# Spreading the expert masks over the partitions with TensorE instead of DMAs

## The chip, the cores and the metric

The kernel runs on one core of a Trainium2 chip. The metric is the time of one execution in microseconds (us) as the device measures it; lower is better. One launch computes the whole output.

## The reference, cut to what matters

The input x has shape (8, 1024, 256). An attention layer with a residual comes first. The second layer is the one that the change touches. Each of its 8192 tokens is routed to 2 of 8 experts, and two iterations update a state (z, v):

```
logits = gelu(x @ router_w1 + b) @ router_w2 + b
topk_p, topk_i = top_k(softmax(logits), 2)
for _ in range(2):
    ctx = concat([z, v])
    shared_ctrl = gelu(ctx @ shared_w1 + b) @ shared_w2 + b
    for each of the token's two experts e:
        h = gelu(ctx @ w1[e] + b1[e]);  ctrl = h @ w2[e] + b2[e]
    z, v = weighted mix of the steps that shared_ctrl and both ctrl give
    (damped by halt = sigmoid(gelu(z @ halt_w1 + b) @ halt_w2 + b))
```

A refining MLP, a residual and a layernorm follow.

## The kernel before, in words

The program has three parts: `attention`, then `mixture` (the routed layer), then `refine`. Every engine runs its own stream, and semaphores join them.

`mixture` works on 16 blocks of 512 tokens. A block has two iterations, and an iteration has four units of 128 tokens (t = 0 to 3). The two iterations of neighbouring blocks are interleaved: the groups of four units go (0,0), (1,0), (0,1), (2,0), (1,1) and so on, each as (block, iteration). While the units of a group run, the first layers of another group run beside them: beside (k,1) those of iteration 0 of block k+2 ("first"; beside (0,0) those of block 1), beside (k+1,0) those of iteration 1 of block k ("second"). There are 15 "first" groups.

Hidden units of all experts are computed for all tokens, five tiles of 128 rows (three full tiles of two experts, L1569 with i = 0 to 2; `EDGE`, with experts 0 and 7; `SHARED`). The choice is made on the hidden values: `pick` (L1426) multiplies them by 0/1 masks of shape 128 x 512 per tile, and a second layer of 3 slots per unit (L1614, L1615) follows. For each block 10 masks are needed, 2 choices (s) by 5 places. A mask row must hold, on each of the 128 partitions, whether a token's choice s is the expert to which that partition belongs.

How a block's masks are made before the change:

- `route(k)` on VectorE writes one-hot rows of the two choices, tokens on partitions.
- The job `MT` on TensorE transposes them (L1598) into a bank of PSUM: 8 partitions for each choice, 512 tokens along them. `mask_columns(k)` (L1410) copies them to SBUF as FP8.
- `spread_masks(k)` on the queue of SyncE writes both to a scratch tensor in DRAM (L1134), waits, and reads them back with 12 broadcasting DMAs (L1140 to L1146).
- `pick` for unit 0 of (k,0) waits for those 12 (L1418).

**Order.** TensorE's order is the list `order`, written by hand. After the three slots of unit t come the jobs that `fills` puts behind it; for a "first" group these are `first_layer(k)[t]` for t = 0, 1, 2, and behind unit 3 come the transposes of the next group. A job writes one of three banks of PSUM, in rotation (`bank`), so a job waits until the bank of the job three before it has been read (`bank_free`). ScalarE follows the same list: per unit three gates (L1259) and two softplus (L1268), which alternate with gelu and so cost two table loads per unit; behind them the reads of the jobs (`read_out`). VectorE follows a loop over units (L1502 to L1540): at t = 2 `integrate(n)` comes first and then `pick(n + 2)`, at the other t the other way round. `integrate` waits for the gates of its unit. `x_lower` (L1355) prepares the transposed inputs of the next first layer, and TensorE's L1560 waits for it.

GpSimd does the lower parts of the hidden values (L1188 to L1193) and small row work.

Of the kernel before, what the change touches and what calls it, by code (L numbers as in the profile page):

```python
# [17 lines left out]
P = 128  # L18
# [33 lines left out]
class Late:  # L52
# [5 lines left out]
    def __init__(self, nc, ctx):  # L58
# [21 lines left out]
        self.mu_col = sb("mu_col", [P, 2])  # L80
        self.share = sb("share", [P, 4])
        self.lower_no = sb("lower_no", [P, EXPERTS, EXPERTS])

# [31 lines left out]

    def loads(self, W, consts):

# [12 lines left out]
        for i, e in ((0, 0), (1, 7)):  # L130
            out.append((self.b1[64 * i:64 * i + 64, EDGE:EDGE + 1], W["expert_b1"][e].unsqueeze(1)))
            for r in (0, 64):
                out.append((self.raw_w2y[r:r + 64, i], W["expert_w2"][e]))
            out.append((self.raw_w2z[64 * i:64 * i + 64, i], W["expert_w2"][e]))
            for r in ((64, 96), (0, 32))[i]:
                out.append((self.raw_w2z[r:r + EXPERTS, i], W["expert_b2"]))
        out += [
            (self.b1[0:64, SHARED:SHARED + 1], W["shared_b1"].unsqueeze(1)),
# [21 lines left out]
def attention(nc, late, x_dram, consts_dram, w_dram, late_dram, x1_dram):  # L160
# [52 lines left out]
    with ExitStack() as ctx:  # L213
# [19 lines left out]
        assert end <= late.start + 4 * late.WIDTH  # L233
        x_in, xn_t, latent_t, rope_a, rope_b, kq_parts, q_rope_parts, cos, sin, w_latent, w_kr, w_qr, w_q, w_kv = early
        late_up = sb("late_up", [P, G3], F32R)
        w_o = sb("w_o", [P, 2, 2, D], F32R)
# [75 lines left out]
        x_first_rstd = sem("x_first_rstd")  # L312
        late_loads = late.loads(late_dram, consts_dram)

# [246 lines left out]
        def _(dve):  # L561
# [150 lines left out]
            def split_late(step):  # L712
# [6 lines left out]
                if step == 0:  # L719
                    dve.wait_ge(late_in, 16 * len(late_loads))  # L720
                    dve.tensor_scalar(late.halt_b2[:], late.halt_b2[:], 0.5, None, ALU.mult)
                    last = dve.tensor_copy(w2y[:], late.raw_w2y[:])
                else:
                    dve.wait_ge(late.split, step)
# [214 lines left out]
def mixture(nc, late, x1_dram, w_dram, xf_dram):  # L939
# [33 lines left out]
    def first_layer(k):  # L973
        return [[("RT", k, 0, 0), ("H", k, 0, SHARED), ("LG", k, 0, 0), ("H", k, 0, EDGE)],
                [("HT", k, 0, 0), ("H", k, 0, 0), ("H", k, 0, 1), ("MT", k, 0, 0)],
                [("H", k, 0, 2)]]

# [20 lines left out]
    def on_act(job):  # L998
        return job[0] in ("XT", "RT", "H", "LG", "HT")

    def on_dve(job):
        return job[0] in ("XT", "MT")

# [12 lines left out]
    with ExitStack() as ctx:  # L1016
# [11 lines left out]
        halt_w2, halt_b2, mu, mu_col, share = late.halt_w2, late.halt_b2, late.mu, late.mu_col, late.share  # L1028
        lower_no = late.lower_no

# [13 lines left out]
        masks = sb("masks", [P, MASKS, 2, 5, BLOCK], F8)  # L1044
        mask_cols = sb("mask_cols", [P, 2, BLOCK], F8)
        shid = sb("shid", [P, 2, 2, BLOCK], F32R)
# [27 lines left out]
        x_loaded = [sem(f"f_x_loaded{q}") for q in range(XS)]  # L1074
        masks_cleared = sem("f_masks_cleared")
        masks_written = sem("f_masks_written")
        masks_in = [sem(f"f_masks_in{q}") for q in range(MASKS)]
        MASK_DMAS = 12
        mask_dram = nc.dram_tensor("mask_scratch", (2, 2, EXPERTS, BLOCK), F8, kind="Internal").ap()
        xf_stored = late.xf_stored  # L1080
# [40 lines left out]
        @block.sync  # L1121
        def _(sp):
            for k in (2, 3, 1):
                if k == 1:
                    sp.wait_ge(late.x1_stored, 16 * BLOCKS)
                sp.dma_start(xs[:, k], blk_v[k]).then_inc(x_loaded[k], 16)
            def spread_masks(k):


                dve_took(sp, ("MT", k, 0, 0))  # L1130
                if k >= 2:
                    sp.wait_ge(masks_in[(k - 2) % MASKS], 16 * MASK_DMAS * ((k - 2) // MASKS + 1))
                for s in range(2):
                    sp.dma_start(mask_dram[k % 2, s], mask_cols[64 * s:64 * s + EXPERTS, k % 2]).then_inc(masks_written, 16)  # L1134
                sp.wait_ge(masks_written, 16 * 2 * (k + 1))
                into, done = masks[:, k % MASKS], masks_in[k % MASKS]
                for s, own, rows in ((0, 0, (64, 96)), (1, 7, (0, 32))):
                    chosen_dram = mask_dram[k % 2, s]
                    for h in range(2):
                        sp.dma_start(into[64 * h:64 * h + 64, s, 1:4],  # L1140
                                     chosen_dram[1 + h:7 + h:2].unsqueeze(0).to_broadcast([64, FULL, BLOCK])).then_inc(done, 16)
                    near, far = (0, 4) if s == 0 else (4, 0)
                    sp.dma_start(into[:, s, far], chosen_dram[own].partition_broadcast(P)).then_inc(done, 16)
                    sp.dma_start(into[64 * s:64 * s + 64, s, near], chosen_dram[own].partition_broadcast(64)).then_inc(done, 16)
                    for r in rows:
                        sp.dma_start(into[r:r + EXPERTS, s, near], chosen_dram).then_inc(done, 16)  # L1146

            sp.wait_ge(masks_cleared, 1)
            for k in range(2):
                spread_masks(k)  # L1150
            for k in range(BLOCKS):
                if k + 2 < BLOCKS:
                    spread_masks(k + 2)
                if k == BLOCKS - 1:
                    job_ready(sp, ("H", k, 1, FULL - 1))
                    for dst, src in refine_loads:
                        sp.dma_start(dst, src).then_inc(late.f_in, 16)
                    n = first_unit[k - 1, 1] + BT - 1
                    sp.wait_ge(upper_picked, 2 * n + 2)
                    sp.wait_ge(lower_picked, 2 * n + 2)  # L1160
                    for q in range(2):
                        sp.dma_start(late.xf[:, q], xf_v[q]).then_inc(late.xf_loaded[q], 16)
                sp.wait_ge(unit_done, first_unit[k, 1] + BT)
                sp.dma_start(xf_v[k], xs[:, k % XS]).then_inc(xf_stored[k % XS], 16)
                if k + XS < BLOCKS:
                    sp.wait_ge(xf_stored[k % XS], 16 * (k // XS + 1))
                    sp.dma_start(xs[:, k % XS], blk_v[k + XS]).then_inc(x_loaded[k % XS], 16)

        @block.gpsimd
        def _(pool):  # L1170
            pool.memset(one_gelu[:], 0.0)
            pool.memset(masks[:, :, 0, 0].bitcast(F32), 0.0)
            pool.memset(masks[:, :, 1, 4].bitcast(F32), 0.0).then_inc(masks_cleared, 1)
            pool.memset(half_neg[:], -0.5).then_inc(cleared, 1)
# [34 lines left out]
        def _(act):  # L1209
# [4 lines left out]
            def read_out(job):  # L1214
# [76 lines left out]
        def _(dve):  # L1291
# [112 lines left out]
            def mask_columns(k):  # L1404

                job = ("MT", k, 0, 0)
                job_ready(dve, job)
                if k >= 2:
# [84 lines left out]
            route(0)  # L1493
            mask_columns(0)
            x_normalize(1)
            expert_shares(0)
# [46 lines left out]
        def _(pe):  # L1543
# [21 lines left out]
            def run(job):  # L1565
# [401 lines left out]
```

## Time and profile before

| what | value |
|---|---|
| median of 3 runs | 2729.12 us (2727.29 to 2732.64) |
| time of the profiled execution | 2727.29 us |
| its span in the trace | 2725.5 us |
| TensorE matmul busy | 91% |
| VectorE busy | 82% |
| ScalarE busy | 69% |
| GpSimd busy | 23% |
| mean granted clock of TensorE | 0.956 of 2.4 GHz |
| `attention` / `mixture` / `refine` | up to 1019 us / 1019 to 2515 us / from 2515 us |

Rows of the timeline begin with the start in us from the beginning of the span and the duration in us. Then come engine (PE is TensorE, DVE VectorE, ACT ScalarE, POOL GpSimd), line, operation, what is written and read, the shapes and the number of instructions that the row merges. In brackets stand the engine's idle time just before and what ended it. A matmul's duration includes its latency: the next one starts before it ends. 1.0 of granted clock is 2.4 GHz and 0.5 is 1.2 GHz.

### The profile page before, as it was taken

To read this page: it belongs to the slowest core of one execution; us is meant where nothing else is said; L and a number is where in the kernel's file an instruction comes from. 1 tells how busy PE (TensorE), PEld (TensorE's weight loads), DVE (VectorE), ACT (ScalarE), POOL (GpSimd) and SP (SyncE) were. 2 spreads that over 40 slices of the span, in tenths; PEclk is the share of its full clock that TensorE was granted. 3 is DMA by queue.
4 is the path that set the end of the run, shared out by engine and by line. 5 is a ranking of instruction groups with operands and counts; after the bars stand their busy time and mean duration, and the time that the engine had idled before them with its cause. 6 is when DMAs were issued, how large, how long until landed. Compare 5 with 4: busy or idle time off the path is not lost. (4 is left out here: it accounts for less than half of the span.)

```text
span 2725.5 us, 42620 instructions
## 1 busy us (share of the span) xinstructions
PE 2485.6 (91%) x15864; PEld 1770.7 (65%) x15864; DVE 2222.9 (82%) x3849; ACT 1880.5 (69%) x2995; POOL 630.7 (23%) x426
## 2 busy tenths in 40 slices
PE   3799999999999968899999999999999999999997
PEld 2233333333333337788888888888888888888997
DVE  4588887888887778798999889888898889887555
ACT  1687777878778846667666666666667666665886
POOL 2113121221312212121212111112111211210676
PEclk8899999999999978999999999999999999999999
DMA  3652635536264611000000000000000000002442
GB/s 99 89 98 74 98 97 95 98 82 98 82 102 77 124 45 39 1 25 20 15 16 25 22 13 16 26 11 22 19 25 10 17 25 18 10 9 72 128 131 78
DMA packets 147327, 146.51 MB, mean 54 GB/s; under 512 B 19922, under 2 KB 127186, under 8 KB 147124
## 3 DMA queue, kind: packets, MB, share of 16 engines
q1 hardware_dynamic: 147124, 143.80, 23.5%
q8 instruction: 128, 2.10, 0.3%
q14 instruction: 75, 0.61, 0.1%
HBM read 97.22 MB, written 46.53 MB: 53 GB/s over the span
## 5 line engine op out<-in xcount | busy, mean ns | idle before, releaser
L539 ACT ACTIVATE probs<-psum_a 128x1024 f32<-128x1024 f32 (+3 forms) x768 | 599.7, 816 | 210.5 <-PE psum_a L896 207.4
L1615 PE MATMUL psum_f<-w,picked 128*128 128x256 f32 (+1 forms) x2304 | 703.0, 339 | 0.0
L1614 PE MATMUL psum_f<-w,picked 128*128 128x256 f32 x2304 | 613.6, 283 | 4.6 <-DVE picked L1426 4.6
L1615 PEld LDWEIGHTS psum_f<-w,picked 128*128 128x128 f32 x2304 | 435.8, 189 | 49.7
L1614 PEld LDWEIGHTS psum_f<-w,picked 128*128 128x128 f32 x2304 | 435.9, 189 | 5.0 <-DVE picked L1426 3.5
L896 PE MATMUL psum_a<-q_stack,k_stack 72*128 72x512 f16 (+3 forms) x1536 | 379.1, 337 | 38.3 <-DMA q_stack<-q_rope_scratch 18.3
L615 DVE TENSOR_SCALAR probs<-probs 128x2048 f32<-128x2048 f32 (+3 forms) x320 | 320.0, 1000 | 82.4 <-ACT probs L539 82.3
L911 PE MATMUL psum_a<-probs,v 128*17 128x512 f32 (+3 forms) x3072 | 334.1, 508 | 11.0 <-DVE attn L627 5.0
L1426 DVE TENSOR_TENSOR picked<-hid,masks 128x512 fp32r<-128x512 f32 x512 | 322.8, 689 | 24.7 <-POOL hid L1193 16.8
L896 PEld LDWEIGHTS psum_a<-q_stack,k_stack 72*128 72x128 f16 x1536 | 98.4, 99 | 369.9 <-ACT probs L539 209.9
L1259 ACT ACTIVATE gates<-psum_f 128x256 f32<-128x256 f32 (+1 forms) x384 | 184.6, 486 | 219.2 <-PE psum_f L1615 179.8
L1560 PE MATMUL psum_f<-ctx_t,w 128*128 128x512 f32 x480 | 208.1, 433 | 49.1 <-DVE ctx_t L1355 48.2
L611 DVE SCALAR_TENSOR_TENSOR probs<-probs,tri 128x512 f32<-128x512 f32 x256 | 192.1, 750 | 70.6 <-ACT probs L539 69.2
L1193 POOL TENSOR_TENSOR hid<-gel,hid 128x512 fp32r<-128x512 f32 x96 | 155.4, 1619 | 342.8 <-ACT hid L1250 341.0
L1188 POOL TENSOR_TENSOR hid<-gel,hid 64x512 fp32r<-64x512 f32 x32 | 47.6, 1488 | 719.6 <-ACT hid L1248 719.6
L1561 PE MATMUL psum_f<-ctx_t,w 128*128 128x512 f32 x480 | 200.0, 417 | 0.0
L1562 PE MATMUL psum_f<-ctx_t,w 128*128 128x512 f32 x480 | 199.9, 417 | 0.0
L1268 ACT ACTIVATE soft_b<-psum_f 128x512 f32<-128x512 f32 (+1 forms) x256 | 124.2, 491 | 104.7 <-PE psum_f L1615 103.3
L1281 ACT ACT_TABLE_LOAD x128 | 164.2, 1283 | 2.3
L1268 ACT ACT_TABLE_LOAD x128 | 164.2, 1283 | 2.3
L1243 ACT ACTIVATE gel<-psum_f,b 128x512 f32<-128x512 f32 x128 | 88.1, 688 | 97.3 <-PE psum_f L1562 94.6
L1560 PEld LDWEIGHTS psum_f<-ctx_t,w 128*128 128x128 f32 x480 | 97.5, 203 | 76.1 <-DVE ctx_t L1355 53.7
(295 smaller groups left out, 5171.2 us busy)
## 6 DMA issues: line engine op xcount, KB each, us to landing
heads_scratch<-kq_parts SPq DMA_DIRECT2D x64, 256.0 KB
k_stack<-heads_scratch SPq DMA_DIRECT2D x96, 128.0 KB
q_stack<-heads_scratch SPq DMA_DIRECT2D x96, 128.0 KB
x_in<-x_dram SPq DMA_DIRECT2D x8, 1024.0 KB, 5.2
x_res<-x_dram SPq DMA_DIRECT2D x16, 512.0 KB, 6.0
xs<-x_scratch SPq DMA_DIRECT2D x16, 512.0 KB, 3.9
xf_scratch<-xs SPq DMA_DIRECT2D x16, 512.0 KB, 2.9
xf<-xf_scratch SPq DMA_DIRECT2D x16, 512.0 KB, 6.3
```

Source lines behind the costliest of these rows:

```text
L539: act.activation(probs[:, s % PROB_SETS, 2 * u:2 * u + 2, q0:512], psum[:, 2 * u:2 * u + 2, q0:512], ACT.Exp, scale=exp_scale).then_inc(ex ...
L611: last = dve.scalar_tensor_tensor(out=pr[:, :, q0:q0 + 128], in0=pr[:, :, q0:q0 + 128], scalar=exp_lo, in1=tri[:], op0=ALU.max, op1=ALU.min)
L615: last = dve.tensor_scalar(pr[:, :, w0:512], pr[:, :, w0:512], exp_lo, exp_hi, ALU.max, ALU.min)
L896: last = pe.matmul(psum[:, n, q0:512], k_stack[:, h, 128 * j:128 * j + 128], q_stack[:, h, 512 * c + q0:512 * c + 512], start=True, stop=True)
L911: last = pe.matmul(psum[32 * u:32 * u + dh + 1, ACC_BANK + gci % 2, q0:512], v[:, b % 2, j, 4 * g + u, :], probs[:, s % PROB_SETS, u, q0:5 ...
L1268: act.activation(soft_b[:, n % 2, slots], src.rearrange("p (s n) -> p s n", n=D), ACT.Softplus).then_inc(b_read, 1)
L1426: dve.tensor_tensor(picked[:, n % 2, s, part], hid[:, hid_set(k, it), part, first:first + 4, tile_of(t)].bitcast(F32), masks[:, k % MASKS, ...
L1560: pe.matmul(out, w[:, 0, c, cols], x_hi, start=(c == 0), stop=False)
L1561: pe.matmul(out, w[:, 0, c, cols], x_lo, start=False, stop=False)
L1562: last = pe.matmul(out, w[:, 1, c, cols], x_hi, start=False, stop=(c == chunks - 1))
L1614: pe.matmul(soft_out, x, cols[:, 1], start=start, stop=stop)
L1615: return pe.matmul(gate_out, x, cols[:, 2] if it == 0 else cols[:, 0::2], start=start, stop=stop)
```

## The change

The DRAM scratch and all 14 DMAs per block go away. Instead a constant `spread_w` (5 places by 128 columns for each choice, one per destination partition, BF16) is multiplied with the 8 rows of transposed one-hots: each of ten jobs `SP` is one matmul with 8 rows and 512 columns whose result is a whole mask in PSUM. ScalarE copies the even ones and VectorE the odd ones to SBUF as FP8. The jobs go through the same three banks. SP 0 stands behind `MT` (after unit 1 of a "first" group), the other nine behind unit 2, two of them ahead of the first-layer job `H` 2 and seven behind it. VectorE takes the odd ones in a new step `spread_rows`, ahead of `integrate` at t = 2. `mask_cols` becomes BF16 with one buffer, and GpSimd's clearing of the mask tiles goes. The constant is loaded with the late weights during `attention` (two more DMAs) and cast by two copies on VectorE.

```diff
@@ Late.loads
+            out.append((tmp[64 * i:64 * i + EXPERTS, 0:5 * P].rearrange("p (i n) -> p i n", i=5), consts["spread"][i]))
@@ split_late, step 0
                     dve.tensor_scalar(late.halt_b2[:], late.halt_b2[:], 0.5, None, ALU.mult)
+                    for r in (0, 64):
+                        dve.tensor_copy(late.spread_w[r:r + EXPERTS], late_raw[r:r + EXPERTS].rearrange("p (i n) -> p i n", i=5))
                     last = dve.tensor_copy(w2y[:], late.raw_w2y[:])
@@ first_layer
         return [[("RT", k, 0, 0), ("H", k, 0, SHARED), ("LG", k, 0, 0), ("H", k, 0, EDGE)],
-                [("HT", k, 0, 0), ("H", k, 0, 0), ("H", k, 0, 1), ("MT", k, 0, 0)],
-                [("H", k, 0, 2)]]
+                [("HT", k, 0, 0), ("H", k, 0, 0), ("H", k, 0, 1), ("MT", k, 0, 0), ("SP", k, 0, 0)],
+                [("SP", k, 0, 1), ("SP", k, 0, 3), ("H", k, 0, 2)] + [("SP", k, 0, i) for i in (5, 2, 7, 4, 9, 6, 8)]]
@@ mixture, buffers
-        mask_cols = sb("mask_cols", [P, 2, BLOCK], F8)
+        mask_cols = sb("mask_cols", [P, BLOCK], BF16)
@@ sync: spread_masks and its calls
-                for s in range(2):
-                    sp.dma_start(mask_dram[k % 2, s], mask_cols[64 * s:64 * s + EXPERTS, k % 2]).then_inc(masks_written, 16)
-                sp.wait_ge(masks_written, 16 * 2 * (k + 1))
...
@@ gpsimd
-            pool.memset(masks[:, :, 0, 0].bitcast(F32), 0.0)
-            pool.memset(masks[:, :, 1, 4].bitcast(F32), 0.0).then_inc(masks_cleared, 1)
@@ scalar, read_out
+                if kind == "SP":
+                    s, place = divmod(i, 5)
+                    act.activation(masks[:, k % MASKS, s, place], src, ACT.Copy, saturate=False).then_inc(act_read, 1)
@@ vector
-                if k >= 2:
-                    dve.wait_ge(masks_written, 16 * 2 * (k - 1))
-                dve.tensor_copy(mask_cols[:, k % 2], bank(job), saturate=False).then_inc(dve_read, 1)
+                if k > 0:
+                    job_ready(dve, ("SP", k - 1, 0, 9))
+                dve.tensor_copy(mask_cols[:], bank(job)).then_inc(dve_read, 1)
+
+            def spread_rows(k, places):
+                for i in places:
+                    job = ("SP", k, 0, i)
+                    job_ready(dve, job)
+                    s, place = divmod(i, 5)
+                    dve.tensor_copy(masks[:, k % MASKS, s, place], bank(job), saturate=False).then_inc(dve_read, 1)
@@ vector, pick
-                    if it == 0:
-                        dve.wait_ge(masks_in[k % MASKS], 16 * MASK_DMAS * (k // MASKS + 1))
+                    act_took(dve, ("SP", k, 0, 8))
+                    dve_took(dve, ("SP", k, 0, 9))
@@ vector, ahead of the loop and in it
             mask_columns(0)
+            spread_rows(0, (1, 3, 5, 7, 9))
...
+                if t == 2 and kind == "first":
+                    spread_rows(k, (1, 3, 5, 7, 9))
                 if t == 2:
                     integrate(n)
@@ tensor, run
+                if kind == "SP":
+                    s, place = divmod(i, 5)
+                    dve_took(pe, ("MT", k, 0, 0))
+                    bank_free(job)
+                    last = pe.matmul(bank(job), spread_w[64 * s:64 * s + EXPERTS, place, :], mask_cols[64 * s:64 * s + EXPERTS, :],
+                                     start=True, stop=True)
```

## Rows read from the trace of the kernel before

**Rows 1.** The page: busy us (share of the span) and instructions of each engine.

```profile
PE 2485.6 (91%) x15864; PEld 1770.7 (65%) x15864; DVE 2222.9 (82%) x3849; ACT 1880.5 (69%) x2995; POOL 630.7 (23%) x426
```

**Rows 2.** Waits of PE, 1050 to 2500 us: total, times, longest.

```profile
PE psum_f L1560 <- DVE ctx_t L1355: 48.2, 13, 3.7
PE psum_f L1582 <- DVE ctx_t L1355: 5.8, 2, 3.4
```

**Rows 3.** Waits of DVE, 1000 to 2500 us: the masks' DMAs.

```profile
DVE picked L1426 <- DMA masks<-mask_scratch: 1.9, 1, 1.9
```

**Rows 4.** Stretches from each of the 13 PE waits to `H` 2: us, busy, PEclk.

```profile
1203.79:1266.91 63.12, 62.86 (x361) 54.54 (x361) 57.00 (x90) 41.60 (x69) 14.12 (x9) 0.97 0.04 11
1295.12:1356.67 61.55, 61.30 (x361) 53.38 (x361) 57.84 (x90) 41.61 (x69) 13.90 (x9) 1.00 0.04 12
...
1567.47:1631.57 64.10, 63.84 (x361) 55.22 (x361) 57.01 (x90) 41.61 (x69) 13.55 (x9) 0.96 0.04 10
...
sum 826.77, PE 823.43 PEld 713.54 DVE 742.07 ACT 540.83 POOL 179.30; mean PE 63.34 PEld 54.89 DVE 57.08 ACT 41.60 POOL 13.79
```

**Rows 5.** Timeline of one block, from `H` 2 behind unit 2.

```profile
1539.25 0.40 PE L1560 MATMUL psum_f<-ctx_t,w 128*128 128x512 f32 x1
1540.66 0.28 PE L1614 MATMUL psum_f<-ws,shid 128*128 128x256 f32 x1
...
1567.47 0.79 PE L1560 MATMUL psum_f<-ctx_t,w 128*128 128x512 f32 x1 [3.71 <-DVE ctx_t L1355]
...
1541.26 0.58 ACT L1259 ACTIVATE gates<-psum_f 128x512 f32<-128x512 f32 x1
...
1542.31 0.69 ACT L1250 ACTIVATE hid<-psum_f,b 128x512 fp32r<-128x512 f32 x1
...
1541.98 0.96 DVE L1455 SCALAR_TENSOR_TENSOR soft_b<-soft_b,xs 128x768 f32<-128x768 f32 x1 [2.73 <-ACT gates L1259]
...
1543.84 1.95 DVE L1457 TENSOR_TENSOR terms<-terms,soft_b 128x768 f32<-128x768 f32 x1
...
1566.73 1.28 DVE L1355 SCALAR_TENSOR_TENSOR ctx_t<-psum_f,ctx_t 128x512 fp32r<-128x512 f32 x2
...
1543.08 1.90 POOL L1193 TENSOR_TENSOR hid<-gel,hid 128x512 fp32r<-128x512 f32 x1 [9.21 <-ACT hid L1250]
```

**Rows 6.** Timeline of the same block, at its `MT`.

```profile
1530.38 0.60 PE L1598 MATMUL psum_f<-ident,onehot 128*128 128x128 f32 x4
1530.74 0.37 PE L1614 MATMUL psum_f<-ws,shid 128*128 128x256 f32 x1
...
1531.02 0.69 DVE L1410 CAST mask_cols<-psum_f 128x512 fp8e4<-128x512 f32 x1 [0.87 <-PE psum_f L1598]
...
1530.60 3.27 POOL L1193 TENSOR_TENSOR hid<-gel,hid 128x512 fp32r<-128x512 f32 x2 [6.18 <-ACT hid L1250]
```

**Rows 7.** Durations, ns min/median/max: copies out of PSUM, a 512-column matmul, a cast.

```profile
L1410 DVE CAST mask_cols<-psum_f x16: 680/692/692, 1037.9 to 2360.8; 128x512 fp8e4<-128x512 f32 x16
...
L1220 ACT ACTIVATE ctx_t<-psum_f x96: 588/597/608, 1020.6 to 2431.6; 128x512 fp32r<-128x512 f32 x96
...
L1560 PE MATMUL psum_f<-ctx_t,w x390: 390/396/796, 1198.5 to 2369.8; 128*128 128x512 f32 x195
...
L733 DVE CAST late_up<-raw_w2z x2: 550/553/556, 967.2 to 967.8; 8x768 fp32r<-8x768 f32 x2
```

**Rows 8.** Timeline where `mixture` starts, in its first group, and near its end.

```profile
1044.43 1.97 PE L1582 MATMUL psum_f<-ident,xs 128*128 128x128 f32 x8 [7.19 <-DVE xs L1348]
...
1072.72 0.60 PE L1598 MATMUL psum_f<-ident,onehot 128*128 128x128 f32 x4
...
1078.86 0.39 PE L1560 MATMUL psum_f<-ctx_t,w 128*128 128x512 f32 x1
...
1074.83 0.68 DVE L1410 CAST mask_cols<-psum_f 128x512 fp8e4<-128x512 f32 x1
...
1081.63 0.96 DVE L1447 TENSOR_TENSOR terms<-soft_b,coef 128x768 f32<-128x768 f32 x1
...
2430.92 0.66 PE L1582 MATMUL psum_f<-ident,vs 128*128 128x128 f32 x4 [2.38 <-DVE ctx_t L1355]
```

More of the change, by code:

```diff
@@ L81, in __init__ @@
         self.share = sb("share", [P, 4])
+        self.spread_w = sb("spread_w", [P, 5, P], BF16)
         self.lower_no = sb("lower_no", [P, EXPERTS, EXPERTS])
@@ L114, in refine_loads, with loads @@
         return out + [(self.bf1[:, m:m + 1], W["refine_b1"][P * m:P * m + P].unsqueeze(1)) for m in range(MC)]
-    def loads(self, W, consts):
+    def loads(self, W, consts, tmp):
         out = []
@@ L234, in attention @@
         x_in, xn_t, latent_t, rope_a, rope_b, kq_parts, q_rope_parts, cos, sin, w_latent, w_kr, w_qr, w_q, w_kv = early
+        late_raw = sb("late_raw", [P, 5 * P])
         late_up = sb("late_up", [P, G3], F32R)
@@ L312, in attention @@
         x_first_rstd = sem("x_first_rstd")
-        late_loads = late.loads(late_dram, consts_dram)
+        late_loads = late.loads(late_dram, consts_dram, late_raw)
         block = ctx.enter_context(nc.Block())
@@ L998, in on_act @@
     def on_act(job):
-        return job[0] in ("XT", "RT", "H", "LG", "HT")
+        return job[0] in ("XT", "RT", "H", "LG", "HT") or job[0] == "SP" and job[3] % 2 == 0
     def on_dve(job):
-        return job[0] in ("XT", "MT")
+        return job[0] in ("XT", "MT") or job[0] == "SP" and job[3] % 2 == 1
     act_value = {job: n + 1 for n, job in enumerate([job for job in jobs if on_act(job)])}
@@ L1028, in mixture @@
         halt_w2, halt_b2, mu, mu_col, share = late.halt_w2, late.halt_b2, late.mu, late.mu_col, late.share
-        lower_no = late.lower_no
+        spread_w, lower_no = late.spread_w, late.lower_no
         assert nc.sbuf_base <= late.rows
@@ L1074, in mixture @@
         x_loaded = [sem(f"f_x_loaded{q}") for q in range(XS)]
[L1075 to L1079, printed above, removed]
         xf_stored = late.xf_stored
@@ L1126, in _ @@
                 sp.dma_start(xs[:, k], blk_v[k]).then_inc(x_loaded[k], 16)
-            def spread_masks(k):
-                dve_took(sp, ("MT", k, 0, 0))
-                if k >= 2:
-                    sp.wait_ge(masks_in[(k - 2) % MASKS], 16 * MASK_DMAS * ((k - 2) // MASKS + 1))
-                for s in range(2):
-                    sp.dma_start(mask_dram[k % 2, s], mask_cols[64 * s:64 * s + EXPERTS, k % 2]).then_inc(masks_written, 16)
-                sp.wait_ge(masks_written, 16 * 2 * (k + 1))
[L1136 to L1150, printed above, removed]
             for k in range(BLOCKS):
-                if k + 2 < BLOCKS:
-                    spread_masks(k + 2)
                 if k == BLOCKS - 1:
@@ L1407, in mask_columns @@
                 job_ready(dve, job)
-                if k >= 2:
-                    dve.wait_ge(masks_written, 16 * 2 * (k - 1))
-                dve.tensor_copy(mask_cols[:, k % 2], bank(job), saturate=False).then_inc(dve_read, 1)
+                if k > 0:
[7 more added lines that the diff above has]
+                    dve.tensor_copy(masks[:, k % MASKS, s, place], bank(job), saturate=False).then_inc(dve_read, 1)
             def pick(n):
@@ L1945 @@
     cos, sin = rope_tables()
+    spread = np.zeros((2, EXPERTS, 5, P), np.float32)
+    for e in range(1, 7):
+        spread[:, e, (e + 1) // 2, HIDDEN * ((e - 1) % 2):HIDDEN * ((e - 1) % 2) + HIDDEN] = 1.0
+    for e in range(EXPERTS):
+        spread[0, e, 0, [64 + e, 96 + e]] = 1.0
+        spread[1, e, 4, [e, 32 + e]] = 1.0
+    spread[0, 0, 0, 0:64] = spread[0, 0, 4] = 1.0
+    spread[1, 7, 4, 64:128] = spread[1, 7, 0] = 1.0
     consts = {"ident": given("ident", np.eye(P, dtype=np.float32)), "cos": given("cos", cos), "sin": given("sin", sin),
-              "lower_no": given("lower_no", np.tril(np.ones((EXPERTS, EXPERTS), np.float32), -1))}
+              "spread": given("spread", spread), "lower_no": given("lower_no", np.tril(np.ones((EXPERTS, EXPERTS), np.float32), -1))}
     x = given("x", np.asarray(inputs["L0_attn_x"]).reshape(TOKENS, D))
```

## The prediction

> **What bounds the kernel now.** I read the page first: TensorE is busy 91% of the span and VectorE 82% [rows 1]. With two engines that full, shares don't decide, so I went to TensorE's waits in `mixture`. Nearly all its idle time there is one wait, 13 times 3.7 us, for VectorE's `x_lower` [rows 2], once per block. The wait for the masks' DMAs, which the change removes, occurs once, with 1.9 us [rows 3]: the DMAs are hidden in all blocks but the first.
>
> Next I laid out one block as a loop. T0 is the moment when TensorE has issued unit 2 and starts `H` 2 (1539.25). ScalarE finishes unit 2's gates and at 1541.98, T0 + 2.73, VectorE starts `integrate`. From there the timeline shows no idle time on VectorE until `x_lower` at 1566.73, and its second copy releases TensorE at 1567.47, T0 + 28.22 [rows 5]. TensorE had nothing to do for 3.71 us by then, so it had arrived at T0 + 24.5. From 1567.47 to the next T0 TensorE is busy without a real gap: 61.55 to 64.1 us in the 13 stretches [rows 4]. So the loop is VectorE from T0 + 2.73 to T0 + 28.22, then TensorE back to T0. Time added on those two legs counts fully; time added to TensorE between T0 and the wait is free up to 3.7 us.
>
> The stretches differ because of the clock. Behind the 3.71 us of idleness TensorE ran at 0.5, that is 1.2 GHz, in 12 of 13 cases (its matmul lasted 0.79 at 1567.47 [rows 5]); after one such wait, at 1295.12, the clock stayed at 1.00 and the stretch took 61.55 [rows 4]. The other twelve are longer by what the slow clock costs, 1.5 to 2.5 us. Together: 826.77 - 13 x 61.55 = 26.6 us that a shorter wait could give back. A wait of 2.38 us at 2430.92 was followed by a 128-column transpose group of 0.66 [rows 8], about as long as the unthrottled group at 1530.38 (0.60) [rows 6], so an idle time of that length did not lower the clock.
>
> **What goes.** The 14 DMAs per block left SyncE's queue alone most of the time; its wait for masks hid behind other work. Removing them and the two memsets is worth nothing except at the start.
>
> **The cost at `MT`.** Today unit 2's first matmul starts at 1530.74, and `mask_cols` is cast at 1531.02 for 0.69 [rows 6]. SP 0 must wait for that cast: 1531.02 + 0.69 + 0.05 = 1531.76. It is one 512-column matmul, priced by its issue interval: the six of `H` 2 take 1540.66 - 1539.25 = 1.41 [rows 5], 0.235 each. I take the same for 8 rows. Unit 2 then starts at 1532.0: +1.3 us, on TensorE's leg. Bounds: 0.8 (the matmul hidden) to 1.6 (switching types costs as much again). Behind the waiting matmul stands all of unit 2, and behind that ScalarE's gates and `integrate`.
>
> **The cost behind unit 2.** Times from T0. Prices: 0.60 to 0.69 per copy of 128x512 out of PSUM on either engine [rows 7], 0.60 between starts; a matmul's result is ready about 0.40 after its start [rows 7].
>
> - SP 1 and SP 3 go at 0 and 0.23, `H` 2 from 0.47 to 1.9, SP 5 and SP 2 until 2.35.
> - SP 7 needs the bank of `H` 2, which ScalarE reads only after the gates: it ended at 1542.31 + 0.69 = T0 + 3.75 [rows 5]. SP 7 issues at 3.8 and SP 4 at 4.0.
> - SP 9 needs ScalarE's copy of SP 2 (3.65 to 4.25): 4.3. SP 6 needs VectorE's copy of SP 7 (4.25 to 4.93): 5.0. SP 8 needs ScalarE's copy of SP 4: 5.2. TensorE goes on at 5.45 instead of 1.41: +4.05, in the free part.
> - VectorE copies SP 9 from 4.85 to 5.5 and only then begins `integrate`, at 5.5 instead of 2.73: +2.8 on its leg. It was idle before, so the earlier copies cost nothing. Bounds: 0.6 (five copies back to back from 0.3: 3.35) to 4.0 (each hand-over 0.2 longer).
>
> One thing comes back. L1457 took 1.95 where the timeline has 0.96 for the same shape at L1455, and GpSimd ran L1193 beside it, 1543.08 for 1.90 [rows 5]. That GpSimd work starts at T0 + 3.83 still and will lie beside copies out of PSUM. Such a copy kept 0.69 at 1531.02 beside a GpSimd run of 1530.60 to 1533.87 [rows 6]. So VectorE gets 1.0 back: +1.8 net, with bounds -0.4 to 4.0.
>
> The Trainium skill (GPSIMD Engine Reference, the table of specifications) says that GpSimd shares its SBUF interfaces with VectorE and collides with instructions that have two SBUF inputs or use both ports. By that rule the copies are spared, as at 1531.02; without it the 1.0 would stay and the sum would be 13 us more.
>
> **What the wait becomes.** TensorE arrives at T0 + 24.5 + 4.05 = 28.55, VectorE's inputs are ready at 28.22 + 1.8 = 30.0. The wait shrinks from 3.71 to about 1.45 us, below the 2.38 after which the clock stayed up. So I expect all 26.6 us of slow clock to vanish.
>
> **The other places.** The two casts in `attention`, 8x640, are near L733's 0.55 [rows 7], 0.48 each, on a VectorE that is full until the end of `attention`: +0.9 (0 to 1.1). At the start, `H` 2's turn and hence GpSimd's row work and `x_normalize` come later by about 2.7, of which the DMA wait gives 1.9 back: +0.8 (0 to 3; TensorE stands 7.19 us there anyway for VectorE [rows 8]). In the first group VectorE casts `mask_cols` only at 1074.83, so SP 0 holds TensorE from 1073.1 to 1075.8: T0 moves from 1078.86 to 1081.6, VectorE, which began `integrate` at 1081.63 [rows 8], begins at T0 + 5.5 = 1087.1, and with 1.0 back this is +4.5 (2 to 6). The last "first" group has no such wait behind it, so its 4.05 on TensorE counts (1.6 to 4.5).
>
> **The sum.** 13 x 1.8 = 23.4; 14 x 1.3 = 18.2 (the second to the fifteenth group); -26.6; + 4.5 + 4.05 + 0.8 + 0.9 = 10.25. Total +25.2 us. The profiled execution took 2727.29; that makes 2752.5. The median of the runs shown lies 1.8 above it, partly spread, so I take 2753, 0.9% slower.
>
> **The rivals.**
>
> *The clock falls while the masks are spread.* Between T0 + 2.35 and 5.45 TensorE only issues single matmuls of 8 rows between waits. If that lowers the clock behind it, unit 3 runs slow and costs TensorE up to the 2.5 us of [rows 4], of which 1.45 are covered: between 1.05 and 2.5 per block (VectorE's own waits for unit 3 may follow), 1.8 taken, and 2.5 in the last group. 2753 + 13 x 1.8 + 2.5 = 2779. Against it: nothing in the trace with gaps this short was followed by slow matmuls. The Trainium skill (TensorE: Matmul & The Clock Gate, "A second HAM failure mode: psum-queue depth-cycling") describes just that: waiting briefly for banks between groups of matmuls lets the clock swing between its levels. By it the time would be 2779; no row here has such a case. 0.14.
>
> *The slow clock stays.* If the wait shrinks less, say because TensorE leaves the spreading soon, or an idle second elsewhere counts too, the 26.6 don't come back: 2753 + 26.6 = 2780. For it: 3.7 us did it in 12 of 13 cases. 0.12.
>
> *Faster: the spreading fits into VectorE's old idle time.* The place is the start of `integrate`, and the price is its delay. VectorE waits 2.73 there anyway, and five copies need 3.0. If TensorE is never held by a bank, the delay is 0.6 and not 2.8, the leg gets 0.4 shorter, and the first and last groups cost 2.3 and 2.9: 13 x (-0.4) + 18.2 - 26.6 + 5.2 + 1.7 = -6.7, 2721. It becomes faster where the delay falls under 2.8 - 25/13 = 0.9. Against it stands ScalarE's reading of `H` 2, not over before T0 + 3.75. 0.11.
>
> *No measurable change.* Delays between those two, 1.0 to 1.7, with the clock recovered, or the change adding only what the clock gives back: 2729. 0.09.
>
> **How the numbers follow.** The forecast has 0.54. A measurement of this kernel can tell about 0.2%, 5.5 us. Slower: 0.54 + 0.14 + 0.12 = 0.80; same 0.09; faster 0.11. The range reaches from 2731, which leaves out the faster case and most of the unchanged one, to 2780, the two dear ones. The forecast's own range, with 13 x 0.8 us either way for the delay and a little for the rest, is 2740 to 2765.
>
> **What would show it.** In the profile after: `integrate` at t = 2 preceded by five casts, its start at T0 + 5.5; L1457 at 0.96 there; unit 2 starting 1.3 us later behind `MT`; TensorE's wait for L1355 at about 1.5 us and the clock at 1.00 behind it; stretches as in [rows 4] of 62.9 us; no table load more on ScalarE (its copies come behind gelu, as L1220 does). I am wrong if the clock row shows 0.5 behind the spreading, if the 3.7 us wait is still there, or if SP 7 doesn't wait for ScalarE.

## The result and the profile after

| | median, us | lowest to highest | runs |
|---|---|---|---|
| before | 2730.88 | 2727.29 to 2737.08 | 4 |
| after | 2782.86 | 2780.39 to 2785.09 | 4 |

The ratio is 1.0186, with a 95% interval of 1.017 to 1.0203: 1.9% slower. The forecast was 2753 with a range up to 2780, so the sign was right and the time lies outside the range. The span grew from 2725.5 to 2779.7 us, by 54.2, where the forecast's sum had 25.2.

The page of the kernel after, busy us and instructions of each engine, answers to [rows 1]:

```profile
PE 2544.2 (92%) x16024; PEld 1787.8 (64%) x16024; DVE 2272.2 (82%) x3931; ACT 1929.6 (69%) x3075; POOL 621.5 (22%) x424
```

The 160 matmuls and 160 copies are there (VectorE's 82 more are 80 casts of masks and two of `spread_w`). The mean granted clock is 0.955 after 0.956 before: the slow clock did not go away. TensorE's waits in `mixture` after the change, 1050 to 2560 us, answer to [rows 2]:

```profile
PE psum_f L1589 <- ACT hid L1225: 19.0, 15, 1.3
PE psum_f L1589 <- DVE mask_cols L1385: 13.3, 15, 2.3
PE psum_f L1546 <- DVE ctx_t L1330: 8.0, 13, 0.6
...
PE psum_f L1589 <- DVE masks L1393: 6.2, 16, 0.4
```

The old wait for `x_lower` (now L1330, waited for by L1546) shrank from 3.7 to 0.6. Three new ones stand at the spreading, L1589: for the cast of `mask_cols`, for ScalarE's read of `H` 2, and for VectorE's copies. The timeline of a block of the kernel after shows them in place. It answers to [rows 5, 6]; here T0 is 1567.58:

```profile
1557.26 0.60 PE L1584 MATMUL psum_f<-ident,onehot 128*128 128x128 f32 x4
1557.90 0.69 DVE L1385 CAST mask_cols<-psum_f 128x512 bf16<-128x512 f32 x1 [0.89 <-PE psum_f L1584]
1558.64 0.39 PE L1589 MATMUL psum_f<-mask_cols,spread_w 8*128 8x512 bf16 x1 [0.79 <-DVE mask_cols L1385]
...
1567.58 0.60 PE L1589 MATMUL psum_f<-mask_cols,spread_w 8*128 8x512 bf16 x2
1568.07 1.29 DVE L1393 CAST masks<-psum_f 128x512 fp8e4<-128x512 f32 x2 [1.98 <-PE psum_f L1589]
...
1571.30 1.28 POOL L1165 TENSOR_TENSOR hid<-gel,hid 128x512 fp32r<-128x512 f32 x1 [10.58 <-ACT hid L1225]
1571.37 0.86 PE L1589 MATMUL psum_f<-mask_cols,spread_w 8*128 8x512 bf16 x3 [1.28 <-ACT hid L1225]
1571.78 1.29 DVE L1393 CAST masks<-psum_f 128x512 fp8e4<-128x512 f32 x2 [0.96 <-PE psum_f L1589]
1572.61 0.94 PE L1589 MATMUL psum_f<-mask_cols,spread_w 8*128 8x512 bf16 x2 [0.39 <-DVE masks L1393]
1572.98 0.95 DVE L1438 SCALAR_TENSOR_TENSOR soft_b<-soft_b,xs 128x768 f32<-128x768 f32 x1
1573.49 0.58 PE L1606 MATMUL psum_f<-ws,shid 128*128 128x256 f32 x1
1573.87 0.63 PE L1607 MATMUL psum_f<-ws,shid 128*128 128x512 f32 x1
...
1574.83 0.96 DVE L1440 TENSOR_TENSOR terms<-terms,soft_b 128x768 f32<-128x768 f32 x1
...
1587.84 1.29 DVE L1330 SCALAR_TENSOR_TENSOR ctx_t<-psum_f,ctx_t 128x512 fp32r<-128x512 f32 x2 [1.61 <-ACT ctx_t L1192]
```

`integrate` starts at 1572.98, T0 + 5.40 (forecast 5.5), and L1440 behind it has its short duration, 0.96. But unit 3 starts at T0 + 5.91 (forecast 5.45) with matmuls of 512 columns that last 0.63 where an unthrottled one has 0.40: the clock is at half speed. VectorE has a new idle time too: it waits 1.61 us at L1330 (1587.84) for ScalarE's copy of what TensorE transposed behind unit 3. Before, there was none in that leg. The same block by stretches, each row with length, busy times and then PEclk: T0 to the wait, the slow part of it, and the wait to the next T0 (answers to [rows 4]):

```profile
1567.58:1600.03 32.45, 30.17 (x183) 25.49 (x182) 27.36 (x51) 22.21 (x38) 2.67 (x2) 0.89 0.09 29
1573.49:1579.20 5.71, 5.71 (x19) 4.93 (x19) 5.53 (x9) 1.36 (x3) 0.00 (x0) 0.50 0.00 0
1600.03:1663.01 62.98, 61.94 (x361) 53.38 (x362) 57.80 (x90) 42.52 (x71) 13.87 (x9) 1.00 0.01 3
```

Such a slow stretch, some 10 to 20 matmuls, stands behind the spreading in the first "first" group and in all 14 others; before, none stood there. Behind the wait for `x_lower` the clock is 1.00 in 13 of 13. The clock's loss moved from one place to the other.

The stretches are of two lengths. The first five of the 12 periods have the longer one, as in the block shown, and take 95.3 to 95.5 us; the other seven have a stretch about half as long and take 93.9.

Where the 54.2 us are, by the first and last of the 13 waits for `x_lower` (1203.79 and 2305.15 before, 1218.38 and 2352.66 after):

| part | forecast | measured |
|---|---|---|
| up to the first wait | +9.3 | +14.6 |
| 12 periods, 91.78 us before, 94.52 after | +13.0 | +32.9 |
| last wait to the end | +3.0 | +6.6 |

### The profile page after: what moved, and what is told of

The parts are those of the page before. It is cut to its first block and busy times, and to the rows that moved or that the text cites. A ratio compares the mean times of both kernels' runs of the same rounds, so it can differ in the third digit from the quotient of the medians.

```text
span 2779.7 us, 43055 instructions
## 1 busy us (share of the span) xinstructions
PE 2544.2 (92%) x16024; PEld 1787.8 (64%) x16024; DVE 2272.2 (82%) x3931; ACT 1929.6 (69%) x3075; POOL 621.5 (22%) x424
## 5 line engine op out<-in xcount | busy, mean ns | idle before, releaser
L1607 PE MATMUL psum_f<-w,picked 128*128 128x256 f32 (+1 forms) x2304 | 721.4, 346 | 0.0
L1606 PE MATMUL psum_f<-w,picked 128*128 128x256 f32 x2304 | 623.7, 288 | 1.2 <-DVE picked L1409 1.2
L1607 PEld LDWEIGHTS psum_f<-w,picked 128*128 128x128 f32 x2304 | 446.9, 194 | 53.4
L1606 PEld LDWEIGHTS psum_f<-w,picked 128*128 128x128 f32 x2304 | 447.3, 194 | 1.4 <-DVE picked L1409 1.4
L1409 DVE TENSOR_TENSOR picked<-hid,masks 128x512 fp32r<-128x512 f32 x512 | 335.3, 715 | 13.1 <-PE psum_f L1607 10.0
L1165 POOL TENSOR_TENSOR hid<-gel,hid 128x512 fp32r<-128x512 f32 x96 | 141.9, 1479 | 366.3 <-ACT hid L1225 364.1
L1546 PE MATMUL psum_f<-ctx_t,w 128*128 128x512 f32 x480 | 198.5, 414 | 9.1 <-DVE ctx_t L1330 8.0
L1548 PE MATMUL psum_f<-ctx_t,w 128*128 128x512 f32 x480 | 190.2, 396 | 0.0
L1547 PE MATMUL psum_f<-ctx_t,w 128*128 128x512 f32 x480 | 190.1, 396 | 0.0
L916 PEld LDWEIGHTS psum_a<-probs,v 128*17 128x17 f32 x3072 | 51.4, 96 | 138.1 <-issue 92.1
```

Of the source, the lines that this page charges most:

```text
L916: last = pe.matmul(psum[32 * u:32 * u + dh + 1, ACC_BANK + gci % 2, q0:512], v[:, b % 2, j, 4 * g + u, :], probs[:, s % PROB_SETS, u, q0:5 ...
L1409: dve.tensor_tensor(picked[:, n % 2, s, part], hid[:, hid_set(k, it), part, first:first + 4, tile_of(t)].bitcast(F32), masks[:, k % MASKS, ...
L1546: pe.matmul(out, w[:, 0, c, cols], x_hi, start=(c == 0), stop=False)
L1547: pe.matmul(out, w[:, 0, c, cols], x_lo, start=False, stop=False)
L1548: last = pe.matmul(out, w[:, 1, c, cols], x_hi, start=False, stop=(c == chunks - 1))
L1606: pe.matmul(soft_out, x, cols[:, 1], start=start, stop=stop)
```

## The experiments

Twelve kernels ran. Each time is a median with its ratio to the kernel before on the same chip and the 95% interval. A filler is a matmul whose result nothing reads. "Falls" counts the places with slow matmuls behind them: of the 13 waits for `x_lower` in kernels made from before, of the 14 spreadings behind the first group in kernels made from after.

**Was the slow clock of before worth 26.6 us?** Twelve fillers stand ahead of the first layer that waits for `x_lower`, in the kernel before:

```
if it == 1 and job[3] == SHARED and 0 < k < BLOCKS - 2:
    dve_took(pe, ("XT", k, it, 0))
    bank_free(job)
    for _ in range(12):
        pe.matmul(bank(job), w1[:, 0, 0, 0:P], ctx_t[:, 0, 0], start=True, stop=True)
```

Three kinds: FP32R over 128 rows, BF16 over 128 rows, and BF16 over the first 8 rows of the same BF16 operands.

> The kernel before, with twelve more matmuls of 128 rows and 512 columns (2.8 us, results overwritten) ahead of SHARED of iteration 1, so that TensorE's wait of 3.71 us becomes one of about 0.9. Theory A (idle time ahead of the wait lowers the clock, and that alone costs 26.6 us over 12 of 13 stretches): every stretch from that wait to H 2 takes 61.55 us, the time is 2731 - 27 = 2704. Rival (the slow matmuls have another cause, such as the work that VectorE has just written being read): the time stays at 2731 and 0.5 still stands behind the wait.

> The control of the 8-row one: the same twelve BF16 matmuls with 128 rows. Both theories: 2704 if the rows decide; if the type (BF16 against the kernel's FP32R) decides, 2731 as with 8 rows.

> The same twelve matmuls ahead of the kernel before's wait, but BF16 and with 8 rows, as the SP jobs of the change have. Theory A1 (a matmul of 8 rows does not keep the clock up, which is why the clock falls behind the spreading of the change though TensorE is idle for only 1.3 us at a time there): the clock still falls behind most waits, time 2731, or within 5 of it. Theory A2 (any matmul counts, and the short waits themselves lower the clock): as with the full ones, 2704.

FP32R: 2703.28 us, 0.9896 (0.9882 to 0.9911), 0 falls. BF16 over 128 rows: 2704.13, 0.9896 (0.9881 to 0.9911), 0 falls. BF16 over 8 rows: 2711.46, 0.9929 (0.9914 to 0.9943), 7 falls. TensorE's waits for `x_lower` are short in the first and the last kind:

```profile
PE psum_f L1565 <- DVE ctx_t L1355: 11.7, 13, 0.9
```

```profile
PE psum_f L1569 <- DVE ctx_t L1359: 6.7, 10, 0.8
```

So the price of the old slow clock was nearly as forecast, 28 us measured against 26.6, and a period with the clock held takes 89.76 us. And TensorE's idle time is not all that counts: with the same number of matmuls and columns, and waits no longer, those over 8 rows left the clock to fall in half of the blocks.

**How short must the wait be?** The same with 4 and with 8 FP32R fillers.

> The kernel before with four instead of twelve full fillers ahead of its wait, which leaves a wait of 2.8 us. If only an idle time near 3.7 us lowers the clock, the gain is that of twelve: 2704. If waits of 2.8 lower it in part of the blocks: between 2704 and 2731.

> The kernel before with eight full fillers ahead of its wait, which leaves a wait of 1.85 us; with four it was 2.75 us and the clock fell in 8 of 13 blocks, with twelve 0.90 us and it fell in none. If the fall needs a long idle time: none of 13, 2704. If it gets rarer step by step: 1 to 5 of 13, 2706 to 2711.

Four: 2713.33, 0.9929 (0.9912 to 0.9945); eight: 2713.40, 0.9934 (0.9917 to 0.995). The waits in the two, four fillers first:

```profile
PE psum_f L1565 <- DVE ctx_t L1355: 35.8, 13, 2.8
```

```profile
PE psum_f L1565 <- DVE ctx_t L1355: 23.7, 13, 1.8
```

The clock fell in 8 of 13 blocks behind 2.8 us and in 7 of 13 behind 1.8 us. Neither gets back all of the 28 us. The inference in the prediction, from one wait of 2.38 us with the clock up behind it, was not safe. Nor does the length of the wait decide alone. With eight fillers all 13 waits last 1.81 to 1.83 us, and the clock fell behind the first and the second and then behind every other one. What sets this pattern is not known here, so such a count is no probability, and 7 against 8 says nothing.

**Is it the clock behind the spreading that costs the missing time?** The kernel after with nine full fillers in the spreading's idle times. They write a bank that holds gates, so they first wait until ScalarE has read it (`gate_read`):

```
+ fillers = {7: 6, 6: 2, 8: 1}.get(i, 0) if k > 0 else 0
+ if fillers:
+     pe.wait_ge(gate_read, SLOTS * (first_unit[(k - 2, 1) if k > 1 else (0, 0)] + 2) + 1)
+ for _ in range(fillers):
+     pe.matmul(psum[:, AG_BANK, :], w1[:, 0, 0, 0:P], ctx_t[:, 0, 0], start=True, stop=True)
  bank_free(job)
```

> The changed kernel, with 9 more full matmuls of 512 columns in the gaps of the spreading (six ahead of SP 7, two ahead of SP 6, one ahead of SP 8, results overwritten). Theory A (the clock falls behind the spreading and that makes up the miss of 30 us): the clock stays at 1.00 behind it in 14 of 14 groups, unit 3 runs at full speed, and the time is the 2753 forecast, plus at most 0.3 us per block where a filler delays an SP job, so 2753 to 2758. Rival (VectorE's hand-overs and its later waits cost it, whatever the clock): 2783 as before, or above by the fillers.

2764.41 us, 1.0114 (1.0097 to 1.0131): 18.5 below the kernel after. The timeline of TensorE in this kernel, behind its T0 at 1561.50:

```profile
1563.94 1.67 PE L1592 MATMUL psum_f<-ctx_t,w 128*128 128x512 f32 x6
...
1567.81 0.39 PE L1611 MATMUL psum_f<-ws,shid 128*128 128x256 f32 x1
1568.03 0.39 PE L1612 MATMUL psum_f<-ws,shid 128*128 128x512 f32 x1
```

Unit 3 starts later here (T0 + 6.31 against 5.91), but its matmuls last 0.39 and the clock is 1.00, 0 falls of 14. T0 to the wait took 30.15 us where the forecast had 30.0, and the wait to the next T0 63.05:

```profile
1561.50:1591.65 30.15, 29.50 (x191) 24.67 (x191) 27.18 (x51) 22.36 (x38) 2.68 (x2) 1.00 0.10 32
1591.65:1654.70 63.05, 62.01 (x362) 53.41 (x363) 57.81 (x90) 42.54 (x71) 13.84 (x9) 1.00 0.01 3
```

The period is 93.1 us (forecast 92.9; 94.5 in the kernel after). With the clock held, the steady part of the forecast holds within 0.3 us per block, and these 0.3 are the fillers' own: `integrate` starts at T0 + 5.67 here, at 5.40 in the kernel after. The whole is still above the 2758 expected, by what the start and the end cost beyond the forecast (below).

VectorE's waits, 1200 to 2360 us, show by which way the slow clock cost time. The first two rows are of the kernel after, the last is of the kernel with fillers:

```profile
DVE ctx_t L1330 <- ACT ctx_t L1192: 18.2, 25, 1.6
DVE picked L1409 <- PE psum_f L1607: 3.6, 5, 0.8
```

```profile
DVE ctx_t L1330 <- ACT ctx_t L1192: 2.7, 12, 0.2
```

The slow unit 3 delays the transposes behind it and ScalarE's copies of them, and VectorE stands still for these in the very leg that bounds the block: from the start of `integrate` to the release of TensorE it took about 27.0 or 25.5 us in the kernel after (long and short slow stretch) and 24.48 with fillers. Twelve waits of 0.2 us or so stand in both kernels, outside that leg.

**Idle time, or rows?** The same nine fillers in the same places, but 8-row BF16 matmuls on SP's own operands:

```
- pe.matmul(psum[:, AG_BANK, :], w1[:, 0, 0, 0:P], ctx_t[:, 0, 0], ...)
+ pe.matmul(psum[:, AG_BANK, :], spread_w[64 * s:64 * s + EXPERTS, place, :],
+           mask_cols[64 * s:64 * s + EXPERTS, :], ...)
```

> The kernel after with the same nine fillers in the same places as in the run with fillers, but each an 8-row BF16 matmul on SP's own operands in place of a 128-row FP32R one; count and columns are the same. If only idle time lowers the clock, it holds as with the full fillers: 2764. If matmuls over 8 rows don't keep it up, slow stretches come back in most of the groups: 2775 to 2783.

2790.09 us, 1.0214 (1.0199 to 1.0229), 7 us above the kernel after. The timeline of TensorE in this kernel, T0 at 1569.53:

```profile
1571.65 0.39 PE L1594 MATMUL psum_f<-mask_cols,spread_w 8*128 8x512 bf16 x2
1571.88 1.45 PE L1592 MATMUL psum_f<-mask_cols,spread_w 8*128 8x512 bf16 x6
1573.23 1.06 PE L1594 MATMUL psum_f<-mask_cols,spread_w 8*128 8x512 bf16 x3
1574.09 1.06 PE L1592 MATMUL psum_f<-mask_cols,spread_w 8*128 8x512 bf16 x2
1574.94 0.63 PE L1594 MATMUL psum_f<-mask_cols,spread_w 8*128 8x512 bf16 x1
...
1576.74 0.63 PE L1612 MATMUL psum_f<-ws,shid 128*128 128x512 f32 x1
```

No row of it has an idle time in brackets, and yet from 1574.09 on the matmuls come 0.43 apart instead of 0.23 and last 0.63. The clock fell in 13 of 14 spreadings. In this place idle time is not needed for the fall: it came in a chain of matmuls over 8 rows. This and the run before differ only in the fillers' operands, in rows and type both, and their times by 25.7 us; that the type alone did nothing was shown ahead of the old wait only. The time is even above the range I gave it: ten of the 12 periods have the longer slow stretch, where the kernel after has five.

**More rows in the spreading itself.** The SP matmuls take 64 rows, of which 56 hold zeros in `spread_w` (one memset on VectorE, once, clears them):

```
- pe.matmul(bank(job), spread_w[64 * s:64 * s + EXPERTS, place, :], mask_cols[64 * s:64 * s + EXPERTS, :], ...)
+ pe.matmul(bank(job), spread_w[64 * s:64 * s + 64, place, :], mask_cols[64 * s:64 * s + 64, :], ...)
```

> The changed kernel with its ten SP matmuls taken over 64 rows instead of 8 (the further rows are zeros); number, columns, order and waits are the same. Theory A1 (matmuls of 8 rows do too little to hold the clock): with 64 rows it falls in fewer than 14 of 14 groups and the time goes from 2783 towards the 2764 that the fillers gave. Theory A2 (the idle time between them lowers it, whatever they do; or rows of zeros do nothing): 2783.

2765.16, 1.0121 (1.0106 to 1.0136), 4 falls of 14, although the waits in the spreading are those of the kernel after:

```profile
PE psum_f L1592 <- ACT hid L1228: 18.9, 15, 1.3
...
PE psum_f L1592 <- DVE masks L1396: 6.2, 16, 0.4
```

This kernel has no fillers, and its blocks without a fall show what the spreading costs by itself. From T0 to the wait, a block without a fall, then one with a fall, and last the wait to the next T0:

```profile
1563.05:1592.94 29.89, 27.12 (x183) 23.26 (x182) 27.18 (x51) 22.56 (x38) 2.66 (x2) 1.00 0.10 32
2028.49:2059.41 30.92, 28.64 (x183) 24.53 (x182) 27.27 (x51) 22.24 (x38) 2.65 (x2) 0.94 0.08 26
1592.94:1655.91 62.97, 61.93 (x362) 53.30 (x362) 57.82 (x90) 42.35 (x70) 13.91 (x9) 1.00 0.01 3
```

A period without a fall takes 92.87 us, which is what the forecast's terms add up to (61.55 + 28.22 + 1.8 + 1.3). A short fall adds 1.0, and the long ones of the kernel after add 2.5.

**The other term: SP 0 behind `MT`.** SP 0 moves from there to the spreading behind unit 2, between SP 5 and SP 2.

```
- ("MT", k, 0, 0), ("SP", k, 0, 0)],
+ ("MT", k, 0, 0)],
- ... for i in (5, 2, 7, 4, 9, 6, 8)
+ ... for i in (5, 0, 2, 7, 4, 9, 6, 8)
```

> The changed kernel with SP 0 moved from behind MT to behind unit 2 (between SP 5 and SP 2). My sum puts 1.3 us per group on TensorE's leg for SP 0's wait, and 2.5 in the first group; moved, it costs VectorE's start of integrate about 0.4 more. If the terms are right: 14 x 0.9 + 2 = 15 us less, 2768. If the wait behind MT was hidden: 2783 or more.

2761.85, 1.0109 (1.0094 to 1.0124), 14 falls of 14. The period fell by 1.40 us, to 93.12. From the wait to T0 TensorE gained 1.36, which bears out the forecast's +1.3 for this step, and `integrate` starts 0.56 later, at T0 + 5.96, where I had 0.4. Periods with a slow stretch of the same length gained 1.16; the rest of the 1.40 is that three of the 12 have the longer stretch instead of five. The whole gained 21 us, but in the profiled executions 4.1 of it is an earlier start of `mixture`, which is scatter (below). The wait of 13.3 us for `mask_cols` is gone from the list, the other stays:

```profile
PE psum_f L1589 <- ACT hid L1225: 17.9, 14, 1.3
...
PE psum_f L1589 <- ACT masks L1203: 4.1, 14, 0.3
```

**Do the two prices add up?** The same with eleven full fillers, `{2: 4, 7: 4, 6: 2, 8: 1}`, then with 64 rows.

> The kernel after with SP 0 behind unit 2 and eleven 512-column FP32R matmuls that nothing reads in the idle times of the spreading. In the order with SP 0 late the profile had a period of 93.1 with the clock at half speed behind the spreading in 14 of 14 groups. Theory (clock and order are two prices that add up): the clock holds, a period loses the 1.3 us that the slow stretch cost there, 91.8, and the run takes 2745 to 2748. Rival (the late SP 0 costs elsewhere what the clock gives back, as the order with unit 2 behind all ten showed): 2757 to 2762.

> Both repairs of the changed kernel in one: 64 rows in the SP matmuls and SP 0 behind unit 2. If the terms add up, a period is 93.1 - 1.3 = 91.8 us, the same as in the kernel before with its slow stretches, and what is left of the loss is the start, the first group and the last: 2740 to 2748. If both only move one and the same wait: 2762.

They don't. With fillers: 2760.31, 1.0107 (1.009 to 1.0124); 0 falls, but a period of 92.88, 0.24 less. TensorE's timeline in it, T0 at 1559.80:

```profile
1562.24 1.20 PE L1592 MATMUL psum_f<-ctx_t,w 128*128 128x512 f32 x4
1563.50 0.39 PE L1594 MATMUL psum_f<-mask_cols,spread_w 8*128 8x512 bf16 x1
1563.81 1.20 PE L1592 MATMUL psum_f<-ctx_t,w 128*128 128x512 f32 x4
...
1567.21 0.38 PE L1611 MATMUL psum_f<-ws,shid 128*128 128x256 f32 x1
```

Unit 3 starts at T0 + 7.41, where it started at T0 + 5.73 without fillers: the fillers, four in 1.2 us, delay the SP behind them and so the copies. `integrate` starts at T0 + 6.78 instead of 5.96, and these 0.82 us eat most of what the clock gives back to VectorE's leg, 0.67 behind a short slow stretch and 2.2 behind a long one. With 64 rows: 2759.87, 1.0101 (1.0086 to 1.0116), and the clock fell in 14 of 14 again. What 64 rows did in the other order they did not do here; rows alone don't decide, and how rows, order and the waits share in it stays open.

**Another order.** Unit 2's `H` behind all ten SPs, so that no SP waits for ScalarE's read of it, with eight fillers:

```
+ [("SP", k, 0, i) for i in (1, 3, 5, 7, 9, 0, 2, 4, 6, 8)] + [("H", k, 0, 2)]
+ fillers = {7: 2, 9: 2, 0: 2, 6: 2}.get(i, 0) if k > 0 else 0
```

> The changed kernel with H 2 behind all ten SP jobs (odd ones first, SP 0 too behind unit 2), and eight full filler matmuls among them. No SP job then waits for ScalarE's reading of H 2, and VectorE's five copies end at T0 + 3.4. If VectorE's late start of integrate (5.4 instead of 2.73) is what the spreading costs beyond the clock: a period of about 90.5 us against 91.8 before and 93.1 with the fillers alone, total about 2724. If VectorE's load itself is the cost: 2755 or more.

2758.94, 1.0096 (1.0081 to 1.0111), 1 fall of 14: a miss by 35 us. VectorE's copies in this kernel, T0 at 1561.29, what GpSimd ran beside `integrate`, and VectorE's next wait for another engine:

```profile
1561.78 3.08 DVE L1393 CAST masks<-psum_f 128x512 fp8e4<-128x512 f32 x5 [0.58 <-PE psum_f L1594]
1564.78 0.95 DVE L1438 SCALAR_TENSOR_TENSOR soft_b<-soft_b,xs 128x768 f32<-128x768 f32 x1
...
1568.62 2.60 DVE L1443 SCALAR_TENSOR_TENSOR xs<-terms,coef,xs 128x256 f32<-128x256 f32 x3
...
1569.63 1.31 POOL L1165 TENSOR_TENSOR hid<-gel,hid 128x512 fp32r<-128x512 f32 x1 [13.81 <-ACT hid L1225]
...
1579.61 0.69 DVE L1330 SCALAR_TENSOR_TENSOR ctx_t<-psum_f,ctx_t 128x512 fp32r<-128x512 f32 x1 [1.37 <-ACT ctx_t L1192]
```

`integrate` did start early, at T0 + 3.49, as meant. But TensorE left the spreading only at T0 + 6.80, unit 3 and the transposes behind it came late, and VectorE, no longer the late one, waited for them, 1.37 us at L1330. I had priced VectorE's leg and taken TensorE's as free. The rest came from GpSimd: its L1165 now runs beside `integrate` again, and L1443 takes 2.60 for its three, where the kernel after has 1.53 (at 1576.82). So VectorE's leg took 27.03 instead of 24.48.

## Why the prediction was wrong, step by step

- **The loop: right with the clock held.** T0 to the wait then took 29.89 with 64 rows and 30.15 with fillers, against 30.0. But "time added to TensorE between T0 and the wait is free up to 3.7 us" held only for TensorE's own idle time. Once unit 3 ran slow or came late enough, VectorE waited for what hangs on it (1.61 at L1330), and TensorE's wait still stood at 0.61.
- **The cost at `MT`: right.** The stretch from the wait to T0 is 62.98 at clock 1.00, against 61.55 at 1.00 in [rows 4]: +1.43, forecast +1.3. Moving SP 0 away gave 1.36 of it back.
- **The cost behind unit 2: right in VectorE, a little low in TensorE.** `integrate` began at T0 + 5.40 (5.5). SP 7 waited for ScalarE as expected, 1.28 us. TensorE left at T0 + 5.91 instead of 5.45, mostly since its last SPs already ran slow (two in 0.94); in the blocks of the 64-row kernel without a fall it left at 5.55.
- **The 1.0 that comes back: right.** L1440 takes 0.96 instead of the 1.95 of [rows 5], and the copies beside GpSimd's 1571.30 to 1572.58 kept 1.29 for two. With the clock held, VectorE's leg from the start of `integrate` took 24.48 instead of 25.49. The rule of the Trainium skill that the prediction quoted (GPSIMD Engine Reference, the table of specifications) agrees with these rows.
- **What failed: the sum has no term for a slow clock behind the spreading.** The prediction wrote "So I expect all 26.6 us of slow clock to vanish". Behind the old wait they did, 13 of 13 at 1.00. But the spreading lowered the clock in its own place, in 14 of 14 blocks, and the sum had put that at nothing, since nothing with gaps this short was followed by slow matmuls in the trace of before. The 12 periods cost 19.9 us more than forecast. A period without a fall takes the 92.87 forecast, so all of it is this clock: five periods at 2.5 and seven at 1.0.
- **The rival that came true, and its price.** It is "the clock falls while the masks are spread", given 0.14 and priced at 2779; measured 2783. Its 1.8 us per block is near the 1.7 measured. But its way was another in part: it charged TensorE, with 1.45 of 2.5 covered by the wait, and mentioned VectorE's waits only in brackets, while the long stretch cost its 2.5 in full and the short one 1.0 of the 1.5 that it cost in [rows 4], nearly all of it through VectorE's waits. And what the start and the end cost beyond the forecast (below) belongs to no rival, so the nearness of 2779 to 2783 is partly luck. The Trainium skill (TensorE: Matmul & The Clock Gate, "A second HAM failure mode: psum-queue depth-cycling") describes brief waits for banks between groups of matmuls that let the clock swing. The spreading with its waits of 1.28 and 0.39 us is such a case, and the trace agrees. The chain of 8-row fillers, without such waits, shows that they are not needed for a fall here.
- **Where the weight went wrong.** The prediction took one wait of 2.38 us ([rows 8]) as proof that idle times of that length do no harm. The same wait, 2.38 us, stands in all fourteen traces, and in eight of them the clock fell at it. The kernel after is one, as this timeline near the end shows:

```profile
2483.25 0.66 PE L1568 MATMUL psum_f<-ident,vs 128*128 128x128 f32 x4 [2.38 <-DVE ctx_t L1330]
...
2484.33 0.63 PE L1607 MATMUL psum_f<-ws,shid 97*128 97x512 f32 x1
```

- **The start: +14.6 instead of +9.3.** The two casts cost as forecast (L726, 0.47 and 0.48). The start of `mixture` lay 3.6 us later, of which 1.0 are the casts. The other 2.6 are within the scatter: that start, 1019.4 before and 1023.0 after, lay at 1017.7 and at 1023.1 in two kernels made from before, with eight and with four fillers, where nothing ahead of it was changed. From there to the first pick's matmul it took 3.5 us more where I had 0.8, and this, 2.7, is the rest of the miss. Part of it may be scatter as well: the stretch took 31.0 us in the kernel before, but 31.6 to 32.1 in the five made from it. From there to the first wait for `x_lower`, with the first group in it, the cost was as forecast, 7.5 against 7.6.
- **The end: +6.6 instead of +3.0.** The kernel with fillers has +5.3 there, so 1.3 of it is the clock; the cause of the other 2.3 stays open.

The miss of about 29 us in the span is thus 19.9 of clock in the 12 periods, 5.3 at the start and 3.6 at the end.

No run takes away the DMAs alone. The forecast priced them at nothing outside the start, and the periods without a fall came out at its sum, so nothing is left over for them there. With the clock held in both places, the kernel with spreading and fillers takes 2764 and the one with DMAs 2703. The fastest kernel of all is the one before with twelve fillers, 1.0% under before and 2.9% under after (2703.28 / 2782.86 = 0.971).

## What to carry to other kernels

A slow clock that a change removes in one place may come back in the next thin place of TensorE, so look at every place where the change puts single small matmuls between waits, and price the slow stretch there before counting the gain. One instance of an idle time without a slow clock behind it is no proof: look for repetitions, or give both outcomes their weight. Where TensorE must stand still at a recurring place for a few us anyway, matmuls over all 128 rows that nobody reads, just fewer than fill the wait, can be worth a per cent; where other work hangs on the matmuls behind them, subtract what they delay (18.5 us gained in one order of the spreading, next to nothing in the other). And when an engine slows down in a place called free, follow what it feeds: the cost came back through VectorE's wait for a copy of TensorE's result.

## What the runs showed of the hardware

- Waits of TensorE and falls of the clock behind them, same place, of 13: 3.71 us 12, 2.76 us 8, 1.82 us 7, 0.90 us none. One profiled execution each; the 7 follow a regular pattern, every other block.
- With twelve matmuls of 512 columns ahead of the wait the clock fell in 7 of 13 blocks where they were over 8 rows, and in none over 128. With nine among the spreading it fell in 13 of 14 against none, there without any idle time. Over 128 rows BF16 and FP32R made no difference ahead of the wait (2704.1 and 2703.3 us). With the SP jobs over 64 rows it fell in 4 of 14 in one order and in 14 of 14 in the other.
- Beside GpSimd's two-input instructions VectorE's own with two SBUF inputs took longer (0.96 to 1.95 us, and three in 2.60 instead of 1.53), and copies out of PSUM did not (0.69).
